# Graph attention: 52 node tiles masked and multiplied for all 1024 rows at once, output rows rewoven

**Profile.** How to read it: one execution, slowest core, us unless ns; L and a number is a source line. 1 busy time by engine, 2 the same in 40 slices (tenths; PEclk the granted TensorE clock), 3 DMA queues, 4 the chain that set the end, 5 groups by cost and what they waited for, 6 DMA issues and landing times.

```text
span 196.9 us, 4414 instructions; the slowest of 8 cores (194.7 to 196.9 us)
## 1 busy us (share of the span) xinstructions
PE 144.5 (73%) x883; PEld 96.9 (49%) x895; DVE 150.4 (76%) x708; ACT 122.1 (62%) x456; POOL 32.7 (17%) x103
## 2 busy tenths in 40 slices
PE   0049078397299999699997997999989999973000
PEld 0047034264156665456654554555778888862000
DVE  0389778998699999999999986899977890276141
ACT  3083699989889789598787984330113268914840
POOL 1260040404204113213434040120000000000000
PEclk9999958859969999889999999999999999998555
DMA  5899999999999999999999999999160000004001
GB/s 118 228 315 217 165 232 260 211 167 206 233 139 228 207 165 264 166 163 161 162 146 154 178 166 167 170 140 137 26 213 1 2 3 0 3 7 158 3 2 58
DMA packets 13216, 28.26 MB, mean 144 GB/s; under 512 B 512, under 2 KB 10752, under 8 KB 12288
## 3 DMA queue, kind: packets, MB, share of 16 engines
q0 software_dynamic: 9488, 16.78, 58.0%
q1 hardware_dynamic: 3408, 10.49, 16.3%
q10 hardware_dynamic: 288, 0.66, 1.5%
HBM read 43.65 MB, written 1.05 MB: 227 GB/s over the span
## 4 chain that ended last, share of the span: by engine, by line
DVE 36%; issue 27%; ACT 22%; DMA 5%; PE 4%; DVEq 2%; ACTq 1%
ACT g L476 9%; DMA adjb<-weights 5%; DVE adjb L859 5%; DVE g L1004 5%; ACT xs L465 3%; DVE ring L849 3%; ACT junk_a L471 3%; DVE st L826 2%; DVE xs L1107 2%; PE psum L752 1%; DVE xs L1160 1%; DVE junk_v L840 1%; ACT junk_v L609 1%; PE psum L722 1%; PE psum L674 1%
## 5 line engine op out<-in xcount | busy, mean ns | idle before, releaser
L714 PE MATMUL psum<-ring,g 128*128 128x512 bf16 x244 | 89.1, 405 | 14.2 <-DVE g L1004 7.7
L715 PE MATMUL psum<-ring,g 128*128 128x259 bf16 x256 | 74.1, 289 | 0.7
L714 PEld LDWEIGHTS psum<-ring,g 128*128 128x128 f16 x256 | 27.3, 107 | 49.0 <-issue 23.6
L465 ACT ACTIVATE xs<-xs,s 128x256 f32<-128x256 f32 x64 | 31.6, 495 | 6.2 <-DVE s L831 6.2
L476 ACT ACTIVATE g<-xs,s 128x256 f16<-128x256 f32 x64 | 27.8, 495 | 4.7 <-DVE s L936 4.7
L1004 DVE SCALAR_TENSOR_TENSOR g<-xs,s,g 128x256 f16<-128x256 f32 x64 | 30.4, 474 | 0.4 <-ACT g L476 0.4
L722 PE MATMUL psum<-adjb,g 128*128 128x256 bf16 x256 | 29.2, 273 | 0.0
L826 DVE BATCH_NORM_STATS2 st<-xs 128x6 f32<-128x256 f32 x64 | 23.6, 410 | 6.4 <-DMA xs<-x_nodes 6.4
L715 PEld LDWEIGHTS psum<-ring,g 128*128 128x128 f16 x256 | 26.1, 102 | 4.8
L849 DVE TENSOR_SCALAR ring<-ring,s 128x768 bf16<-128x768 bf16 x64 | 26.6, 416 | 0.6 <-issue 0.2
L722 PEld LDWEIGHTS psum<-adjb,g 128*128 128x128 f16 x256 | 25.0, 98 | 3.9
(11 more groups left out here) (148 smaller groups left out, 160.5 us busy)
## 6 DMA issues: line engine op xcount, KB each, us to landing
ring<-adj_a POOLq DMA_DIRECT2D x7, 1536.0 KB, 33.4
xs<-x_nodes SPq DMA_DIRECT2D x7, 1024.0 KB, 9.9
adjb<-adj_b POOLq DMA_DIRECT2D x8, 512.0 KB, 17.0
ring<-adj_a POOLq DMA_DIRECT2D x2, 768.0 KB, 16.4
xs<-x_nodes SPq DMA_DIRECT2D x2, 512.0 KB, 8.5
xs<-x_rows SPq DMA_DIRECT2D x1, 1024.0 KB, 8.4
out_rows<-xs SPq DMA_DIRECT2D x1, 768.0 KB, 4.0
adjb<-weights ACTq DMA_DIRECT2D x1, 384.0 KB, 7.0
```

Source lines behind the costliest of these rows:

```text
L465: act.activation(h_tile(t), h_tile(t), ACT.Relu, bias=nsum[:, t:t + 1], scale=2.0, accum_out=hs[:, t:t + 1]).then_inc(h_ready, 1)
L714: pe.matmul(acc_a[h][0], lhs, mask[:, 0:BANK], **flags)
L715: i = pe.matmul(acc_a[h][1], lhs, mask[:, BANK:ROWS_A + MEANS], **flags)
```

**Old kernel.**

- time, median of 3 (lowest to highest): 198.38 us (197.82 to 198.86)
- profiled execution's own time: 198.46 us
- its span, slowest core (core 4): 196.9 us (cores: 194.7 to 196.9)
- mean granted clock of PE, core 4: 0.908
- busy PE / DVE / ACT / POOL: 144.5 / 150.4 / 122.1 / 32.7 us
- packets of the GpSimd DMA queue: 9488, 16.78 MB, 58.0% of 16 engines' span

**Computes.**

```python
h = relu(layernorm(x))                       # x: [8192, 256]
logx = logmap0(h, 1); Wx = logx[:, 1:] @ W_gcn
fun7 = proj(expmap0([0, Wx], 1), 1); h_in = logmap0(fun7, 1)
h = h_in @ W_att                             # [8192, 256]
e = h @ a_att[:256] + (h @ a_att[256:]).T
att = softmax(where(adj > 0, e, -9e15), axis=1)   # [8192, 8192], about 8 edges a row
emb = proj(elu(att @ h), 1)
out = expmap0(sigmoid(logmap0(emb, 1)), 1)
return x + out
```

**Change tried.** Tiles 0 to 51 are masked for all 1024 rows in one DVE instruction and multiplied for all rows in the wide stage (3 matmuls for each weight load pair in place of 2). For tiles 52 to 63 the split stays, so that 12 narrow tiles are left; their columns lie in a buffer of their own. The ring is 40 tiles of 1028 instead of 32 of 772 and is loaded in 16 groups of 4 tiles. The rows of the narrow stage come first in a tile. The weights are loaded by SP's queue behind the first x chunk, and the copies of gram and joined weights come earlier on ACT and ahead of the first tile on PE. In the row work the sigmoid is made of Exp, Ln, Exp on up to 3 row tiles at once, in place of Tanh and a halving Copy; its sum of squares goes from ACT to DVE, and its norm from a Newton iteration on DVE to Ln and Exp on ACT. Batch 1's elu and norms stand ahead of batch 0's sigmoid squares and finish. The diff, cut:

```diff
-GA, RING = 8, 4
-GB = 8
-WEIGHT_TILES = 16
+RING = 40
+LATE_TILES = 12
+SPLIT = TILES - LATE_TILES
+GROUP = 4
+GROUPS = TILES // GROUP
+X_AFTER = {4: 0, 5: 2, 6: 4, 7: 5, 8: 7}
+WEIGHT_TILES = 4
 MEANS = 3
-WA = ROWS_A + 4
+WA = ROWS + 4
...
+        lateb = late_rows.rearrange("p k d -> p (k d)").bitcast(BF16).rearrange("p (t i) -> p t i", i=ROWS_B)[:, 0:LATE_TILES, :]
...
+        SIG_GROUPS = ((0, 3), (3, RT_A)) + tuple((k, k + BRT) for k in range(RT_A, 2 * RT, BRT))
...
+        ZPOS = {SPLIT + 2 * k - 1: k for k in range(2, RT_A)}
...
+                if c in X_AFTER:
+                    sp.wait_ge(adj_loaded[X_AFTER[c]], 16)
                 load_x(c)
-            for q in range(TILES // GB):
-                sp.wait_ge(adjb_loaded[q], 16)
+                if c == 0:
+                    sp.dma_start(att_all, weights[:, 0:DH * D + D]).then_inc(att_loaded, 16)
+                    sp.dma_start(wgt_all, weights[:, DH * D + D:]).then_inc(weights_loaded, 16)
...
+            def load_a(q):
+                b = (q + 1) * GROUP
+                after(pool, used_a, b - RING)
+                if b == RING:
+                    pool.wait_ge(joined, 2)
+                slots = slice((b - GROUP) % RING, (b - 1) % RING + 1)
+                columns = slice(0, ROWS) if b <= SPLIT else slice(ROWS_B, ROWS)
+                pool.dma_start(ring[:, slots, columns], adj_group(q)).then_inc(adj_loaded[q], 16)
 
             def load_b(q):
-                if q * GB == TILES - WEIGHT_TILES:
-                    pool.wait_ge(joined, 2)
-                pool.dma_start(adjb[:, q * GB:(q + 1) * GB, :], adjb_group(q)).then_inc(adjb_loaded[q], 16)
+                lows_done(pool, 3 * RT)
+                pool.dma_start(lateb[:, q * GROUP:(q + 1) * GROUP, :], lateb_group(q)).then_inc(lateb_loaded[q], 16)
...
+                    load_a(RING // GROUP - 1)
+                if 2 <= c <= 4:
+                    load_a(2 * c + 6)
+                    load_a(2 * c + 7)
+                if c == 4:
+                    for q in range(LATE_TILES // GROUP):
                         load_b(q)
...
+                    gram_copy()
+                    joined_copy()
...
+            def sig_exps(n):
+
+                a, b = SIG_GROUPS[n]
+                act.wait_ge(y_ready, b)
+                rows = slice(a % RT, (b - 1) % RT + 1)
+                act.activation(exp_rows[:, rows, :], elu_rows[:, rows, :], ACT.Exp, scale=-1.0).then_inc(sig_exp, 1)
+
+            def sig_logs(n):
+                a, b = SIG_GROUPS[n]
+                act.wait_ge(sig_exp, n + 1)
+                rows = slice(a % RT, (b - 1) % RT + 1)
+                act.activation(exp_rows[:, rows, :], exp_rows[:, rows, :], ACT.Ln, bias=ones[:, 0:1]).then_inc(sig_log, 1)
+
+            def sigs(n):
+                a, b = SIG_GROUPS[n]
+                act.wait_ge(sig_log, n + 1)
+                rows = slice(a % RT, (b - 1) % RT + 1)
+                act.activation(exp_rows[:, rows, :], exp_rows[:, rows, :], ACT.Exp, scale=-1.0).then_inc(sig_ready, 1)
 
             def cosh_rows(i):
 
                 ks = slots_of(i)
-                act.wait_ge(norm_ready, i + 1)
-                for row, scale in ((14, 0.5), (15, -0.5)):
+                act.wait_ge(sig_squared, BATCHES[i][1])
+                act.activation(e8[:, 9, ks], e8[:, 9, ks], ACT.Ln, bias=tiny[:, 1:2]).then_inc(sig_norm_log, 1)
+                act.wait_ge(sig_norm_log, i + 1)
+                for row, scale in ((10, 0.5), (13, -0.5)):
+                    act.activation(e8[:, row, ks], e8[:, 9, ks], ACT.Exp, scale=scale).then_inc(sig_norm_ready, 1)
+                act.wait_ge(sig_norm_ready, 2 * i + 1)
+                for row, scale in ((14, 1.0), (15, -1.0)):
                     act.activation(e8[:, row, ks], e8[:, 10, ks], ACT.Exp, scale=scale).then_inc(cosh_ready, 1)
...
+            def elu_stage(i):
+                a, b = BATCHES[i]
+                exp_row(a)
+                for k in range(a, b):
+                    if k + 1 < b:
+                        exp_row(k + 1)
+                    square_row(k)
+
+            elu_stage(0)
+            ln_rows(0)
+            act.wait_ge(used_b, LATE_TILES)
+            evict([(agg[:, 0, ROWS_A:ROWS], acc_b[0])])
+            sig_exps(0)
+            sig_logs(0)
+            elu_stage(1)
+            ln_rows(1)
+            sig_exps(1)
+            sigs(0)
+            sig_logs(1)
+            sigs(1)
+            sig_exps(2)
+            sig_logs(2)
+            sigs(2)
+            cosh_rows(0)
+            cosh_rows(1)
...
+                if t == 0:
+                    pe.wait_ge(gram_ready, 1)
+                    pe.wait_ge(joined_copied, DH)
                 for h in range(DH):
                     for part in range(2):
                         lhs = g[:, t, part, h * P:(h + 1) * P]
                         flags = dict(start=(t == 0 and part == 0), stop=(t == TILES - 1 and part == 1))
-                        pe.matmul(acc_a[h][0], lhs, mask[:, 0:BANK], **flags)
-                        i = pe.matmul(acc_a[h][1], lhs, mask[:, BANK:ROWS_A + MEANS], **flags)
+                        i = pe.matmul(acc_a[h][0], lhs, mask[:, ROWS_B:ROWS_B + BANK], **flags)
+                        if t < SPLIT:
+                            i = pe.matmul(acc_b[h], lhs, mask[:, 0:ROWS_B], start=(t == 0 and part == 0), stop=False)
+                        i = pe.matmul(acc_a[h][1], lhs, mask[:, ROWS_B + BANK:ROWS + MEANS], **flags)
                 i.then_inc(used_a, 1)
 
             def tile_b(t):
-                pe.wait_ge(maskb_ready, t + 1)
+                pe.wait_ge(maskb_ready, t - SPLIT + 1)
                 for h in range(DH):
                     for part in range(2):
-                        i = pe.matmul(acc_b[h], g[:, t, part, h * P:(h + 1) * P], adjb[:, t, :],
-                                      start=(t == 0 and part == 0), stop=(t == TILES - 1 and part == 1))
+                        i = pe.matmul(acc_b[h], g[:, t, part, h * P:(h + 1) * P], lateb[:, t - SPLIT, :],
+                                      start=False, stop=(t == TILES - 1 and part == 1))
                 i.then_inc(used_b, 1)
...
-            for t in range(TILES):
+            for t in range(SPLIT, TILES):
                 tile_b(t)
-                if t == MEAN_AT:
+                if t == SPLIT + 1:
                     mean()
+                    z_rows(0)
+                    z_rows(1)
...
+                edges = mask_tile(t)[:, 0 if t < SPLIT else ROWS_B:ROWS]
                 dve.tensor_scalar(edges, edges, 0.0, beta[:, t:t + 1], ALU.is_gt, ALU.mult).then_inc(mask_ready, 1)
 
 
 
-            MASKS_EARLY, MASKS_MID, MASKS_MEAN = 0, 36, 10
-            MASKS_B = {len(CHUNKS) - 1: (0, MASKS_EARLY)}
+            MASKS_MID = 8
 
             def mask_b(t):
-                if t % GB == 0:
-                    dve.wait_ge(adjb_loaded[t // GB], 16)
-                dve.tensor_scalar(adjb[:, t, :], adjb[:, t, :], 0.0, beta[:, t:t + 1], ALU.is_gt, ALU.mult)\
-                   .then_inc(maskb_ready, 1)
+                if t % GROUP == 0:
+                    dve.wait_ge(lateb_loaded[(t - SPLIT) // GROUP], 16)
+                edges = lateb[:, t - SPLIT, :]
+                dve.tensor_scalar(edges, edges, 0.0, beta[:, t:t + 1], ALU.is_gt, ALU.mult).then_inc(maskb_ready, 1)
...
+            last_ends = ends()
             for t in range(*CHUNKS[-1]):
                 mask(t)
+                next(last_ends, None)
                 low(t)
-                if t == TILES - 4:
-                    ends_all()
-            for t in range(MASKS_EARLY, MASKS_MID):
+            ends_all()
+            for t in range(SPLIT, SPLIT + MASKS_MID):
...
+            def elu_stage(i):
+
+                a, b = BATCHES[i]
+                empty_row(a)
+                own.settle()
+                weight_row(a)
+                fill_row(a)
+                for k in range(a, b):
+                    if k + 1 < b:
+                        empty_row(k + 1)
+                    clip_row(k)
+                    if k + 1 < b:
+                        own.settle(but=1)
+                        weight_row(k + 1)
+                    own.settle(but=1 if k + 1 < b else 0)
+                    elu_row(k)
+                    if k + 1 < b:
+                        fill_row(k + 1)
...
+            def scale_row(k):
+
+                s = k % RT
+                dve.wait_ge(scale_ready, batch_of[k] + 1)
+                dve.wait_ge(elu_squared, k + 1)
+                dve.tensor_scalar(elu_rows[:, s, :], elu_rows[:, s, :], e8[:, 8, s:s + 1], None, ALU.mult).then_inc(y_ready, 1)
+
+            def sig_square(k):
+
+                s = k % RT
+                dve.wait_ge(sig_ready, sig_of(k) + 1)
+                dve.scalar_tensor_tensor(out=elu_rows[:, s, 1:D], in0=exp_rows[:, s, 1:D], scalar=1.0,
+                                         in1=exp_rows[:, s, 1:D], op0=ALU.mult, op1=ALU.mult,
```

(145 more changed lines are left out.)

94 lines of the change are left out of this document (38 added, 56 removed).

**Outcome.** Slower: a run takes 0.69% more time than it did.

The changed kernel takes 199.7 us (199.31 to 200.15) against 198.47 us in the same comparison: a ratio of 1.0069 (1.0041 to 1.0096), so 0.7% slower: clear of the noise, though small. The traced execution is the longest of its four (200.15 us). Its slowest core's span is 198.6 us (core 0), the others lie between 194.8 and 197.2 us; before they lay between 194.7 and 196.9 us.

What follows compares the result with a forecast made beforehand. The prediction took DVE to set the pace between 60 and 100 us, PE having slack, with serial row work after the wide stage. Plus 9 (wide stage), minus 16 (tail), minus 1 (earlier x) gave 190.5 us, range 185 to 197.

Steps and rivals of the forecast that it cites:

- The last wide tile: End of the wide stage: forecast 9 us later than before, at 150 instead of 141 us.
- the slack of PE: Wide stage: a tile needs about 1.8 us of PE against DVE's 1.85, so slack absorbs most of 24 us moved.
- the lower clock between 24 and 60 us (0.76): PE early in the wide stage: with the gram steps it leaves a backlog; no size of its own.
- The earlier x: Start of the kernel: x arriving earlier was to take 1 us off the time.
- the strongest case for slower: Wide stage held by PE's lower clock or late adjacency, ending near 160 us; tail stalls on cross-waits: 201 us; slower 0.08.
- The table loads of ACT: Row work on ACT: table loads of 1.28 us go, along with Tanh, halving and the Newton chains.
- The tail, from the last wide tile to the end: Serial row work after the wide stage: about 39 to 40 us in place of 56, a gain of 16.
- wide stage to batch 0's last elu product: First term of the tail: 9 us for six rows.
- second eviction, batch 1's elu and norms: Term of the tail: 8 us for evict and batch 1's elu and norms.
- batch 1's sigmoid: Term of the tail: 5 us for batch 1's sigmoid, with exponentials run in large pieces.
- squares, factors, finish: Term near the end of the tail: 10 us for squares, factors and finish.
- store: Last term of the tail: 4 us for the store.

**Why the prediction was wrong.**

The forecast was 190.5 us (185 to 197) and faster; measured were 199.7 us and 0.7% slower. The main cause of the slowdown: 24 us of narrow matmuls were moved into the wide stage, where PE (TensorE) had little slack, so the stage became PE's and ended 11.9 us later on the slowest core (first eviction, the copy of the sums out of PSUM, at 154.10 instead of 142.21 us), which is more than the 10.2 us by which the tail behind it got shorter. With half of those columns left out and nothing else changed, that eviction came at 147.07 us and the time was 193.73 us. In three kernels that differ from the changed one only in the row work the slowest eviction was at 153.05 to 153.71 us, so 154.10 is a little high, not exceptional.

Against the forecast two steps failed. The last wide tile ended at 153.8 us and not at 150 us (3.8 us), for want of a price for the low clock, and the tail behind it took 44.8 us and not 39 to 40 us (5 us), because the row work was priced without its start-up and without the waits of its engines for each other and for the second eviction.

**Which engine bounds the wide stage: a backlog was forecast, but too small for the slowest core.** The prediction said that the slack of PE would absorb most of the moved work and that the last wide tile would end 9 us later, at 150 us. A wide tile measured 1.75 us on PE, near the 1.8 assumed, and 1.95 us with its share of the gram steps (8 small matmuls behind every fourth tile). For DVE (VectorE) the prediction assumed 1.85 us, which no row shows; DVE went through its 64 tiles in 1.78 us each before and 1.81 us each after (25.0 to 140.6 us on core 0). So as long as the gram steps ran (to 104 us) PE had no slack at all. 52 wide tiles, 12 tiles of 1.31 us and 8 gram steps of 0.79 us add up to 113 us, which from PE's first tile at 26.28 us would end at 139 us. The last tile ended at 153.8 us on core 0. Of the 14.5 us between, 6.4 us are PE's waits for DVE between 35 and 53 us (1.56, 3.22 and 1.60 us), and by the spacing of the matmuls about 7 us are matmuls run at half clock, at the start (1.7 us) and behind the second wait (5 us); about 1 us is left unassigned. The evictions of the eight cores lay between 150.32 and 154.10 us, with a median of 151.8 us, 10 us later than before: the 9 us were close for most cores, but the metric is the slowest core, and there it was 12.

**The clock: named, but given no price.** The prediction mentioned the lower clock between 24 and 60 us (0.76) and gave it no number of its own. Behind PE's waits the granted clock of core 0 was 0.50, the 1.2 GHz level, from 48 to 60 us, while core 4 had 0.82. Matmuls of 512 columns started 0.43 us ahead of their successors there, and 0.22 us once the clock was back. The Trainium skill, in "TensorE: Matmul & The Clock Gate", section "Part 1: The HAM clock gate", says that an idle array is gated to half rate and that activity releases it, and gives 426.7 and 215.7 ns between matmuls of 512 columns at the two rates; the traces here agree with both numbers. With 33 matmuls that nobody reads put into those gaps the clock was 1.00 in this stretch on all cores, the slowest eviction came at 150.47 us and the changed kernel took 196.41 us, 1.05% faster than the kernel before (0.9895, 0.9878 to 0.9911). From the gram step at 53 us to the eviction the slowest core took 101.05 us, and 97.4 us with the gaps filled: these 3.7 us are nearly the whole difference between the 150 us forecast and the 153.8 us measured. The half clock ahead of 53 us cost nothing, as PE waited for DVE there anyway. The same filling in the kernel before raised its clock too (0.50 to 0.86 on one core) and left its time where it was (198.33 us, 1.0009, 0.9995 to 1.0023). So the change made the kernel pay for a low clock that it had had for nothing.

**The earlier x: a gain of 1 us that didn't arrive.** The first statistics began at 5.54 instead of 7.95 us. But the first of nine adjacency loads, issued one behind the other from 6.06 us on, landed 18.89 us after its issue, and DVE waited 2.19 us for it before the first mask. PE's first tile started at 26.28 us, before at 26.08 us. Whether fewer loads at once would have let the first land sooner was not tried.

**Late adjacency as the strongest case for slower: half right.** That case had the stage held by PE at a lower clock or by adjacency, ending near 160 us. The first half is what happened, at 153.8 us. The adjacency did come late: on seven of the eight cores masks waited for it near 84 or 100 us, up to 2.84 us at a time. But PE had a backlog and never stood behind 60 us, so this cost nothing. It comes into play once PE is relieved: with half of the moved columns left out PE waited 4.0 us for DVE on the slowest core, which in turn waited 5.1 us for loads between 78 and 101 us. The other part of that case, that the rewoven rows would stall on their cross-waits and bring nothing, fell: with the old row work the kernel took 206.69 us, so the rewoven rows are worth 7 us. The table loads of ACT (ScalarE), 1.28 us each and three in the row work before, are gone from it, as forecast.

**The tail, from the last wide tile to the end: 39 to 40 us forecast, 44.8 us measured.** The terms, forecast and measured on core 0:

| stretch | forecast | measured |
|---|---|---|
| wide stage to batch 0's last elu product | 9 us | 16 us (153.8 to 169.8) |
| norms | 3 us | 2.6 us (169.8 to 172.4) |
| second eviction, batch 1's elu and norms | 8 us | 11 us (172.4 to 183.4) |
| batch 1's sigmoid | 5 us | 5.0 us |
| squares, factors, finish | 10 us | 5.7 us (188.4 to 194.1) |
| store | 4 us | 4.5 us |

Two terms failed. The first, 9 us for six rows, left out the 3.3 us of eviction, sums and z rows ahead of the first row, and so put a row at 1.5 us; it takes 2.06, more than the 1.75 before the change. DVE stood 0.60 to 0.71 us in each row for ACT's Exp, a wait between the two engines that the 9 us left out. The new order fills the next row only after this row's product, so fill, reciprocal, ACT's Exp and clip form one loop; with the fill put ahead of the product a row took 1.73 us and the kernel 197.34 us. The other is the second eviction: PE had finished the narrow tiles at 165.7 us, but DVE evicted only at 173.33 us, behind batch 0's norms, and the 8 z matmuls behind it (the product with the joined weights) took 3.77 us at clock 0.50. With that eviction behind the fifth row the kernel took 197.43 us, 2.3 us less. No run has the two repairs of the tail and the filled gaps together, so whether they add up is open. The terms for squares and finish were 4 us too large, which hid part of this.

**What to carry to other kernels.**

Before work is moved onto an engine with slack, add up that engine's work for the whole stage, its gaps and its clock included, on the slowest core: once it sets the pace, its earlier waits can't be made up, and a low clock that was free is paid for. Compare the stage ends of all cores, since a stage bound by an engine whose clock differs from core to core scatters more. An engine that waits is no bound yet: here late loads held DVE on seven cores and cost nothing, as PE had a backlog. In a loop of row work over two engines, count the round trip of one row, not the busy times.

**What the runs showed that was not expected.**

More work made the changed kernel faster: 33 matmuls of 512 columns, read by nobody, took 3.3 us off (199.7 to 196.41 us). In the kernel before, 37 such matmuls changed nothing that could be measured, though PE ran 59 instead of 31 matmuls between 48 and 60 us on core 3 (16 of them fillers). The cores' evictions, within 1.8 us of each other before (140.98 to 142.73 us), lay 3.8 us apart after (150.32 to 154.10), and 2.1 us apart with the gaps filled. In one and the same execution four cores of the changed kernel came out of their wait near 52 us at half clock and four at full clock, with evictions at 152.50 to 154.10 and at 150.32 to 151.12 us.
